# Indirect DMAs of GpSimd: gathers without a bounds check, scatters with the bound in one register

## What was changed

The helper that issues the gathers of the message phases passes no bound any more. The scatters take their bound from a register of GpSimd that is loaded once, at the start of GpSimd's part of the message phases, in place of an integer given with each scatter.

```diff
@@ -1200,6 +1200,7 @@
         GS = [SS[0], SS[1], OF[0], OF[1]]
 
         mark_sems, mark_base = {}, {}
+        last_row = []
 
         def mark_sem(eng, name):
             if (eng, name) not in mark_sems:
@@ -1224,14 +1225,13 @@
 
             for q in tiles_of(i):
                 nc.gpsimd.indirect_dma_start(out=dst[:, q * D:(q + 1) * D], out_offset=None, in_=tab,
-                                             in_offset=bass.IndirectOffsetOnAxis(ap=ids[:, i * Q + q:i * Q + q + 1].bitcast(U32), axis=0),
-                                             bounds_check=tab.shape[0] - 1, oob_is_err=False).then_inc(arrived.sem(i), 16)
+                                             in_offset=bass.IndirectOffsetOnAxis(ap=ids[:, i * Q + q:i * Q + q + 1].bitcast(U32), axis=0)).then_inc(arrived.sem(i), 16)
 
         def scatter(pool, src, ids, i, done):
 
             for q in tiles_of(i):
                 nc.gpsimd.indirect_dma_start(out=out, out_offset=bass.IndirectOffsetOnAxis(ap=ids[:, i * Q + q:i * Q + q + 1].bitcast(U32), axis=0),
-                                             in_=src[:, q * D:(q + 1) * D], in_offset=None, bounds_check=N - 1,
+                                             in_=src[:, q * D:(q + 1) * D], in_offset=None, bounds_check=last_row[0],
                                              oob_is_err=False).then_inc(done.sem(i), 16)
 
         def spread(coef, i):
@@ -2059,6 +2059,7 @@
         with nc.Block() as block:
             @block.gpsimd
             def _(pool):
+                last_row.append(pool.to_reg(N - 1))
                 run("pool", pool, 2)
```

## The program it belongs to

```python
edge_index = jnp.stack([src, dst])
x = _layernorm(x + _L0_gnn_ref(x, edge_index, ...))              # h[dst], h[src], two matmuls, segment_max over dst
x = _layernorm(x + _L1_gnn_ref(x, edge_index, ...))              # LSTM step on rows, then two graph convolutions
x = _layernorm(x + _L2_gnn_ref(x, W0, b0, W1, b1, W2, b2, src, dst))
x = _layernorm(x + _L3_gnn_ref(x, edge_index, edge_weight, ...)) # two weighted graph convolutions

def _gcn_conv(x, W, b, src, dst, norm, n_nodes):
    h = x @ W
    msg = h[src] * norm[:, None]
    out = jax.ops.segment_sum(msg, dst, num_segments=n_nodes)
    return out + b
```

## Where the time went without the edit

| | |
|---|---|
| time, median of 3 runs | 4646.92 us (4645.14 to 4650.16) |
| profiled execution, its own time | 4649.36 us |
| its span in the profile | 4647.6 us |
| busy: TensorE, VectorE, ScalarE, GpSimd | 3314.1, 3098.6, 2337.6, 2276.2 us |
| GpSimd's instructions | 2314 |
| moved through GpSimd's own DMA queue | 69,248 packets, 115.07 MB |
| DMA over the span | 81 GB/s |

### Profiler output for the unedited kernel

The page is one execution under the profiler, slowest core; times in us unless marked ns, Lnnn a source line. Parts: engine busy times, 40 slices in busy tenths (PEclk is TensorE's granted clock), DMA queues, the critical chain, the costliest instruction groups (busy, mean ns, idle before and its releaser), DMA issues. The chain is left out here.

```text
span 4647.6 us, 54828 instructions
## 1 busy us (share of the span) xinstructions
PE 3314.1 (71%) x12193; PEld 1928.6 (41%) x12193; DVE 3098.6 (67%) x9461; ACT 2337.6 (50%) x4535; POOL 2276.2 (49%) x2314
## 2 busy tenths in 40 slices
PE   6577777777766488777669888977777677766543
PEld 3233433343333244354446444544444334444332
DVE  6888888888454466577877665665558665656554
ACT  4444444343555266666764555555555444455443
POOL 0076600000663677553536673756635444347777
PEclk9788888888888799898889999998889877788766
DMA  0000000000111444465536453644336433234422
GB/s 16 16 16 19 17 13 13 13 13 14 32 32 31 86 125 124 112 165 154 130 95 175 93 111 70 164 106 96 86 89 170 100 88 84 71 94 130 120 82 68
DMA packets 498827, 375.92 MB, mean 81 GB/s; under 512 B 82032, under 2 KB 444561, under 8 KB 498520
## 3 DMA queue, kind: packets, MB, share of 16 engines
q1 hardware_dynamic: 429370, 258.50, 20.1%
q0 software_dynamic: 69248, 115.07, 11.9%
HBM read 209.04 MB, written 167.45 MB: 81 GB/s over the span
## 5 line engine op out<-in xcount | busy, mean ns | idle before, releaser
L1226 POOL DMA_INDIRECT got_rows<-tab_x,ix_src_row x392 | 413.6, 1055 | 302.2 <-issue 300.4
L1226 POOL DMA_INDIRECT got_rows<-tab_x,ix_dst_in_s x294 | 306.8, 1043 | 299.1 <-issue 257.8
L1226 POOL DMA_INDIRECT got_more<-tab_back,ix_src_end x294 | 299.4, 1018 | 267.2 <-PE bank L1289 187.7
L398 DVE TENSOR_TENSOR b_dense_lstm<-b_dense_lstm 128x500 f32<-128x500 f32 (+1 forms) x129 | 88.0, 682 | 510.2 <-ACT b_dense_lstm L393 498.4
L1256 DVE TENSOR_TENSOR_SCAN sums<-same,sums,bank 128x512 f32<-128x512 bf16 x264 | 337.0, 1276 | 135.4 <-issue 87.9
L393 ACT ACTIVATE b_dense_block<-bank,b_L_b 128x500 f32<-128x500 f32 x416 | 278.1, 676 | 214.2 <-PE bank L385 213.5
L274 PE MATMUL bank<-ident,out_rows_dense_block 125*128 125x125 f32 x832 | 167.8, 368 | 281.5 <-DVE out_rows_dense_block L354 271.5
L1522 PE MATMUL bank<-ident,got_rows 128*128 128x128 f32 x400 | 128.2, 344 | 336.5 <-DVE sums L1256 307.4
L393 ACT ACTIVATE b_dense_gcn<-bank,b_L_b 128x500 f32<-128x500 f32 x208 | 140.6, 676 | 352.6 <-PE bank L424 202.3
L1050 POOL COPY part<-rec 128x160 f32 x10 | 3.2, 318 | 602.2 <-DVE rec L1024 579.3
L274 PEld LDWEIGHTS bank<-ident,out_rows_dense_block 125*128 125x128 f32 x832 | 135.8, 194 | 342.4 <-issue 330.4
(11 more groups left out here) (385 smaller groups left out, 9885.9 us busy)
## 6 DMA issues: line engine op xcount, KB each, us to landing
dense_rows<-in_x SPq DMA_DIRECT2D x104, 250.0 KB
same<-same_d SPq DMA_DIRECT2D x200, 128.0 KB, 4.6
tab_x<-out_rows_b SPq DMA_DIRECT2D x100, 256.0 KB, 2.7
resid<-tab_x SPq DMA_DIRECT2D x100, 256.0 KB, 3.5
out<-out_rows_dense_last SPq DMA_DIRECT2D x100, 250.0 KB
tab_x<-out_rows_a SPq DMA_DIRECT2D x75, 256.0 KB, 5.9
tab_back<-out_rows_a SPq DMA_DIRECT2D x75, 256.0 KB, 3.5
resid<-tab_z SPq DMA_DIRECT2D x50, 256.0 KB, 3.2
```

The source lines that it names most:

```text
L1226: nc.gpsimd.indirect_dma_start(out=dst[:, q * D:(q + 1) * D], out_offset=None, in_=tab, in_offset=bass.IndirectOffsetOnAxis(ap=ids[:, i * ...
```

## Forecast, written ahead of the run

The prediction took GpSimd's issuing of indirect DMAs to pace three stages; savings of 70, 30, 36 and about 4 us, together 140 off 4647, gave 4510 us, range 4460 to 4622.

## On the chip

The kernel now needs 0.86% less time.

| | before | after |
|---|---|---|
| time, median | 4646.03 us (4641.56 to 4650.16, 4 runs) | 4604.69 us (4599.92 to 4613.75, 4 runs) |
| profiled execution | 4649.36 us | 4613.75 us |
| its span | 4647.6 us | 4610.6 us |
| GpSimd busy | 2276.2 us | 2189.5 us |
| instructions in the trace | 54,828 | 53,065 |

The ratio is 0.9914, with a 95% interval of 0.9895 to 0.9932: 41 us, or 0.9%, faster. The 1763 instructions that the trace has less are the register moves: 1568 of the gathers and 196 of the scatters are gone, and one is new.

The account below looks back on a forecast made before the run.

Parts of the forecast that it names:

- the gap: Between indirect DMAs on GpSimd: 0.28 of the 0.30 us vanishes with the register move, taken as a serialization by the register.
- The second piece of evidence: Two copies with no move between them follow with no idle time, taken as support for the register serialization.
- the DMA itself unchanged: Each indirect DMA in the stages between keeps its length of 1.00 to 1.05 us on GpSimd.
- The less favourable case: The 0.25 us starts an indirect DMA and stays; 0.05 us saved on some 600 paced DMAs, 30 us; no own chance.
- The forecast's count: Last two stages: eight indirect DMAs for each of some 19 blocks, 2.2 us a block or 43 us each.
- where GpSimd paces: GpSimd's issuing paces the first message stage and last two; waits there: TensorE 60.7 us, ScalarE 62.9, VectorE 73.1.
- the forecast's sum: First message stage 70 us, last two stages 30 and 36, stage starts and final scatters about 4; together 140 us.
- 82 us of gaps: Gaps of the first message stage's 294 gathers; TensorE's wait allows about 80 us, of which 70 was taken.

Follow-up runs that it names:

- a kernel without checks: Changed kernel with one register move put ahead of every gather, only 38 of which the trace has; 4605.27 us, ratio 0.9925 to the kernel before.
- the five kernels: Kernel before (4646.03 us), changed kernel (4604.69), and the changed kernel with checks back without moves (4647.59), with moves ahead of gathers (4605.27), with memsets (4604.25).

## Review

### Why the forecast was right in its direction and wrong in its size and its reason

The forecast was 140 us off, to 4510 us, from gaps between the indirect DMAs that would vanish with the register moves; measured were 41 us, at 4604.69 us. The gaps stayed and something else became shorter, so that the direction came right is luck.

**The main cause.** The bounds check costs 0.053 us inside each gather: with the check the median gather takes 1.000 us on GpSimd, without it 0.947. With the checks put back but their bounds held in registers, and so with three moves in place of 1568, a gather took 0.997 us again and the kernel 4647.59 us, 1.002 (1.001 to 1.003) of the kernel before, which took 4637.29 us beside it. So the checks are the whole gain and the moves none of it. The size of the gain differs: 41 us where the changed kernel itself ran, and 32 us on the chip of the experiments, where a kernel without checks took 4605.27 us. That is 42 us less than with the checks put back; why the latter is 10 us slower than the kernel before stays open.

The time comes where GpSimd sets the pace. In the first message stage, where it issues gather after gather, 294 gathers took 302.2 us before and 282.1 after, 20.1 us less, and the stage became 21.2 us shorter. 15.6 us of that are 294 x 0.053; the other 4.5 are fewer gathers that were stretched (23 took over 0.1 us more than the median before, 12 after), whose cause stays open. The first backward sum of layer 2 and the last phase have 98 gathers each, 98 x 0.053 = 5.2 us, and became 5.8 and 5.4 us shorter. These three hold 32 of the 37 us by which the two profiled spans differ. The 2.4 and 3.2 us of two other stretches are not assigned: the first was there with the checks as well (727.1 us against 730.1), the second came and went from kernel to kernel (224.5 us before, 221.3 after, and 224.3 in a run without checks that had a memset put into 128 of the gaps).

**The step that failed: the gap.** The forecast took 0.28 of the 0.30 us between two indirect DMAs as a serialization by the register move, because the move ran only after the DMA before had ended and the next DMA 0.25 us after the move. That the move stands in the gap is no evidence that it makes it. Without any move the gap is still 0.30 us, and in none of the five kernels are two indirect DMAs of the message phases closer than that; with a memset of 0.09 us put into it, it stays 0.30 to 0.31 us from the end of one DMA to the start of the next, and the stage keeps its length (411.6 against 411.3 us). The second piece of evidence, copies that follow each other with 0.0 us idle, was true and beside the point: it tells how other instructions follow each other, and the memset likewise starts 0.04 us after a DMA. The gap is between one indirect DMA and the next.

**The other term that failed: the DMA itself unchanged.** It was the only part of the issue that changed. The forecast took the DMA as unchanged: it counted instructions that leave the queue and gave the check inside the instruction no price; no row of the profile before had an indirect DMA without a check to take one from. The less favourable case that it named, 4617 us, is near the result by luck: it took 0.05 us for the move and its issue off some 600 DMAs, and what went was 0.053 us of check. The forecast's count is off too: it reckoned with 19 blocks in each of the last two phases, which have 25, with 196 indirect DMAs each; their gaps come to about 55 us a phase at 0.28 us, not 43.

**What held: where GpSimd paces.** The forecast named three stages that GpSimd's issuing paces: the first message stage and the last two. The first gave back all of what its gathers lost (21.2 us for 20.1), and so did the last (5.4 us for 98 x 0.053). In the second-last GpSimd also issues DMA after DMA, but of the 5.0 us that its 98 gathers lost the stage gave back only 1.5 (262.2 us before, 260.7 after): its scatters took 1.2 us more, GpSimd waited 1.0 us more between its DMAs, and 1.3 us more before the last phase's first gather. Over the five kernels that stage took 260.2 and 262.2 us with the checks and 259.1 to 261.5 without, so no gain is clear there. A stage that the forecast had not named, the first backward sum of layer 2, was paced by GpSimd too (160.2 us before, 154.4 after).

The four layer 2 sums behind it, in which GpSimd waits for other engines, gave nothing: 588 gathers became about 31 us shorter (588 x 0.053) and their 1075.8 us became 1076.0, while GpSimd's waits for TensorE there grew from 93 to 129 us. What the forecast's sum would have been worth had the gap gone stays open: in the first stage TensorE's wait of 60.7 us in 300 (54.6 after) limits how much of 82 us of gaps it could give.

**The Trainium skill beside this.** The Trainium skill, "DMA: Bandwidth & Descriptors", section "Anatomy of one DMA — SWDGE (gpsimd) path", puts descriptor generation as small and variable and the dispatch at about 50 ns within a fixed cost of about 2 us. The traces do not split a DMA in this way, but for these indirect DMAs of 128 rows the issuing is not small: each held GpSimd for 0.94 to 1.00 us (the usual gather without and with the check), the next started 0.30 us after it, and in the first message stage that, not the landing of the data, set the rate. The measurement decides here.

### What to carry to other kernels

When an instruction stands inside a gap, ask whether the gap is longer by it: look for the same gap without it, or put something harmless into it, before giving the gap to it. Where gathers issued by GpSimd pace a stage, count the stage's gathers times what each of them loses; the same saving in stages that another engine paces is lost. The bounds check of a gather is worth leaving off where the row numbers are known to be in range and GpSimd's gathers pace a stage; loading its bound once, in place of once for each DMA, gained nothing here.

### What the runs showed of the hardware that was not expected

- A bounds check makes a gather of 128 rows by indirect DMA 0.053 us longer on GpSimd (1.000 us with it, 0.947 without), whether its bound comes from a fresh move or from a register loaded long before (0.997 us, against 0.944 without a check on the same chip). A scatter without a check was not run.
- Two indirect DMAs in a row are at least 0.30 us apart on GpSimd, from end to start, and this time is free for other short work of the same engine: a register move of 0.03 us, or 128 memsets of 0.09 us, cost nothing there.
